# Attention of an attention and mixture-of-experts kernel: half-tiles in two banks against whole tiles in four

## The edit

The attention loop is rebuilt. A step now is a whole tile: products of 128 x 1024, three buffers of them in place of six halves, sums in four banks (two tiles of two banks), four steps for a group in place of eight. The projections go tile by tile through one bank in place of two tiles through two; the sums of k and the output projection share one bank (`CO`), and so do the inverse norm and the layer norm's means and variances, which move from SBUF to PSUM. ScalarE now forms the inverse norm as exp(-ln(norm + eps)), in place of an addition and a reciprocal on VectorE. Some small operands of the routing move to PSUM too. TensorE's program sums tile 0 of the next group at the end of an iteration; the layer norm is split, so that ScalarE applies it later than it forms its factors; the logits of a group, and the later parts of its routing, come one iteration later. Expert and output stages keep their work, with other banks.

```diff
-    PF = 6
+    PF = 3
...
-        QKV = banks("QKV", 2)
-        CUM = banks("CUM", 2)
-        CK = banks("CK")
-        OP = banks("OP")
+        QKV = banks("QKV")
+        CUM = banks("CUM", 4)
+        CO = banks("CO")
...
+        rnrm = CO[:, 0:TILES * HEADS]
+        mv = CO[:, 0:2 * TILES * 2].rearrange("p (n j s) -> p n j s", n=2, s=2)
+        at = GT // 2
+        rev, l2 = (LG[:, at + n * BT * E:at + (n + 1) * BT * E].rearrange("p (t e) -> p t e", e=E) for n in (0, 1))
+        at += 2 * BT * E
+        m1, rtot = LG[:, at:at + BT], LG[:, at + BT:at + 2 * BT]
...
+            def project(g, j):
+                q = TILES * g + j
                 pe.wait_ge(S["xT_s"], g + 1)
-                wait(pe, S["exv_d"], 2 * (2 * g + b))
-                wait(pe, S["qk_d"], 2 * g + b)
-                for j in (0, 1):
-                    dst = QKV[:, j * GT:j * GT + 3 * C]
-                    t = 2 * b + j
-                    mm(dst, xT[:, t * P:(t + 1) * P], wqkv[:], start=True, stop=False)
-                    last = mm(dst, ones_r[:], bias[:, 0:3 * C], start=False, stop=True)
-                last.then_inc(S["qkv_p"], 1)
+                wait(pe, S["exv_d"], 2 * q)
+                wait(pe, S["qk_d"], q)
+                mm(QKV[:, 0:3 * C], xT[:, g % 2, j * P:(j + 1) * P], wqkv[:], start=True, stop=False)
+                mm(QKV[:, 0:3 * C], ones_r[:], bias[:, 0:3 * C], start=False, stop=True).then_inc(S["qkv_p"], 1)
...
-            def cumulate(g, i):
-                h = 8 * g + i
-                pe.wait_ge(S["pr_d"], h + 1)
-                wait(pe, S["ap_d"], h - 1)
-                second = (i // 2) % 2 == 1
-                dst = CUM[:, h % 2 * GT:(h % 2 + 1) * GT]
-                last = mm(dst, tri[:], pf[:, h % PF, :], start=True, stop=not second)
-                if second:
-                    last = mm(dst, ones[:], pf[:, (h - 2) % PF, :], start=False, stop=True)
+            def cumulate(g, j):
+                m = TILES * g + j
+                pe.wait_ge(S["pr_d"], m + 1)
+                wait(pe, S["ap_d"], m - 1)
+                for h in (0, 1):
+                    dst = CUM[:, (2 * (m % 2) + h) * GT:(2 * (m % 2) + h + 1) * GT]
+                    last = mm(dst, tri[:], pf[:, m % PF, h * GT:(h + 1) * GT], start=True, stop=j % 2 == 0)
+                    if j % 2 == 1:
+                        last = mm(dst, ones[:], pf[:, (m - 1) % PF, h * GT:(h + 1) * GT], start=False, stop=True)
                 last.then_inc(S["cum_p"], 1)
...
+            for u in range(-2, G + 3):
+                g, n, f, t, s = pair(u), pair(u + 1), pair(u + 2), pair(u - 1), pair(u - 2)
+                k = ENDS.get(u - 3)
+                if g is not None:
+                    cumulate(g, 1)
+                if t is not None:
+                    transpose_ctx(t)
+                if n is not None:
+                    project(n, 1)
+                if k is not None:
+                    rank_of(k)
+
+                if t is not None:
+                    out_project(t)
+                if g is not None:
+                    cumulate(g, 2)
+                if n is not None:
+                    project(n, 2)
+                if f is not None:
+                    transpose_x(f)
+                if s is not None:
+                    logits(s)
+
+                if g is not None:
+                    cumulate(g, 3)
+                if n is not None:
+                    project(n, 3)
+
+                if n is not None:
+                    cumulate(n, 0)
+                    cumulate_k(n)
+                if f is not None:
+                    project(f, 0)
+                if t is not None:
+                    transpose_x1(t)
...
+            def inverse_norm(g):
+                act.wait_ge(S["nrm_d"], g + 1)
+                wait(act, S["rn_d"], g)
+                nc.scalar.activation(lnn[:], nrm[:], ACT.Ln, bias=c_epsn[:]).then_inc(S["lnn_d"], 1)
+                act.wait_ge(S["lnn_d"], g + 1)
+                wait(act, S["qs_d"], g)
+                nc.scalar.activation(rnrm, lnn[:], ACT.Exp, scale=-1.0).then_inc(S["rn_d"], 1)
...
+            for u in range(-2, G + 3):
+                g, n, f, t, s = pair(u), pair(u + 1), pair(u + 2), pair(u - 1), pair(u - 2)
+                k = ENDS.get(u - 3)
+                if k is not None:
+                    nt = BATCHES[k][1] * TILES
+                    act.wait_ge(S["rt"], RT * k + RT_A + 3)
+                    nc.scalar.activation(ed[:, 0:nt], dlt[:, 0:nt], ACT.Exp).then_inc(S["ede_d"], 1)
+                if t is not None:
+                    ctx_out(t)
+                if n is not None:
+                    exp_v(n, 1)
+
+                if n is not None:
+                    exp_v(n, 2)
+                if f is not None:
+                    x_out(f)
+                if t is not None:
+                    layernorm_1(t)
+                if s is not None:
+                    logits_out(s)
+
+                if n is not None:
+                    exp_v(n, 3)
+                if t is not None:
+                    x1_apply(t)
+                    x1_again(t)
...
-                ts(nrm_e[:], nrm[:], EPS_NORM, None, ALU.add).then_inc(S["nrme_d"], 1)
             def norm_c(g):
-                dve.wait_ge(S["nrme_d"], g + 1)
-                wait(dve, S["qs_d"], g)
-                nc.vector.reciprocal(rnrm[:], nrm_e[:]).then_inc(S["rn_d"], 1)
...
+                   rnrm.rearrange("p (j h o) -> p j h o", o=1, h=HEADS).to_broadcast([P, TILES, HEADS, D]),
                    ALU.mult).then_inc(S["qs_d"], 1)
...
-            def apply_q(g, i):
-                h, j, side = 8 * g + i, i // 2, i % 2
-                dve.wait_ge(S["cum_p"], h + 1)
+            def apply_q(g, j):
+                m = TILES * g + j
+                dve.wait_ge(S["cum_p"], m + 1)
                 dve.wait_ge(S["qs_d"], g + 1)
-                wait(dve, S["ctx_d"], h - 2)
-                q = qs[:, g % 2, j, side * 64:side * 64 + 64].rearrange("p (h o d) -> p h o d", o=1, d=D)
-                tt(zz[:, h % 3, :].rearrange("p (h e d) -> p h e d", e=D, d=D),
-                   CUM[:, h % 2 * GT:(h % 2 + 1) * GT].rearrange("p (h e d) -> p h e d", e=D, d=D),
-                   q.to_broadcast([P, HEADS // 2, D, D]), ALU.mult).then_inc(S["ap_d"], 1)
-
-            def contract(g, i):
-                h, j, side = 8 * g + i, i // 2, i % 2
-                dve.wait_ge(S["ap_d"], h + 1)
+                wait(dve, S["ctx_d"], m - 1)
+                tt(zz[:, m % 2].rearrange("p (h e d) -> p h e d", e=D, d=D),
+                   CUM[:, m % 2 * OUTER:(m % 2 + 1) * OUTER].rearrange("p (h e d) -> p h e d", e=D, d=D),
+                   qs[:, g % 2, j, :].rearrange("p (h o d) -> p h o d", o=1, d=D).to_broadcast([P, HEADS, D, D]),
+                   ALU.mult).then_inc(S["ap_d"], 1)
...
+            for u in range(-2, G + 3):
+                g, n, f, t = pair(u), pair(u + 1), pair(u + 2), pair(u - 1)
+                k = ENDS.get(u - 3)
+                if g is not None:
+                    apply_q(g, 0)
+                    contract(g, 0)
+                if n is not None:
+                    features(n, 1)
+                if k is not None:
+                    tails(k)
+                    slots(k)
+
+                if g is not None:
+                    apply_q(g, 1)
+                    contract(g, 1)
+                if n is not None:
+                    features(n, 2)
+                if t is not None:
+                    residual_1(t)
+
+                if g is not None:
+                    apply_q(g, 2)
+                if t is not None:
+                    shift_1(t)
+                if g is not None:
+                    contract(g, 2)
+                if n is not None:
+                    features(n, 3)
                 k = ENDS.get(u - 2)
+                if k is not None:
+                    choose(k)
+
+                if g is not None:
+                    apply_q(g, 3)
+                if n is not None:
+                    norm_a(n)
+                    norm_b(n)
+                if g is not None:
+                    contract(g, 3)
+                if k is not None:
+                    weigh_and_count(k)
+                if f is not None:
+                    features(f, 0)
+                if n is not None:
+                    norm_c(n)
...
-                    if k < NB and 8 * g + i >= 8 * (sum(BATCHES[k]) + 2):
-                        scatter(k, sent)
-                        sent += 1
-                        if sent == 2 * TILES * BATCHES[k][1]:
-                            k, sent = k + 1, 0
+                for j in range(TILES):
+                    product(g, j)
+                    for _ in range(2):
+                        if k < NB and TILES * g + j > TILES * (sum(BATCHES[k]) + 3):
```

More of the change, by code:

```diff
@@ L17 @@
 D = P // HEADS
-HALF = P // 2 * D
+OUTER = P * D
 EPS_NORM = 1e-6
@@ L301, in transpose_x @@
                 pe.wait_ge(x_in[g % XB], 16 * (g // XB + 1))
```

(136 more changed lines are left out.)

84 lines of the change are left out of this document (41 added, 43 removed).

## The computation

```python
qkv = x @ w_qkv.T + b_qkv
q, k, v = split(qkv, 3)                      # 16 heads of D = 8
q_prime, k_prime = elu(q) + 1, elu(k) + 1
kv_cumsum = cumsum(einsum('bhtd,bhte->bhtde', k_prime, v), axis=2)
context = einsum('bhtd,bhtde->bhte', q_prime, kv_cumsum)
norm = einsum('bhtd,bhtd->bht', q_prime, cumsum(k_prime, axis=2))
out = context / (norm + 1e-6)
x = layernorm(x + out @ w_out.T + b_out)
weights, indices = top_k(softmax(x @ router), 2); w = softmax(weights)
x = layernorm(x + sum over the 2 experts of w * ((silu(x @ gate) * (x @ up)) @ down))
```

## The kernel as it stood

| | |
|---|---|
| time, median of 3 | 756.79 us (756.53 to 760.57) |
| profiled execution: its own time, span | 760.6 us, 758.9 us |
| TensorE busy, share of the span | 555.7 us, 73% |
| VectorE | 479.4 us, 63% |
| GpSimd | 448.1 us, 59% |
| ScalarE | 218.1 us, 29% |
| mean granted TensorE clock | 0.862 |
| chain that ended last | PE 30%, POOL 25%, DVE 18%, issue 15%, DMA 5%, ACT 4% |

### Profiler output for the unedited kernel

One profiled execution on the slowest core, in us unless ns is written; L12 is line 12 of the kernel. 1 busy time (PEld: TensorE's weight loads), 2 busy tenths in 40 slices (PEclk: granted clock), 3 DMA queues, 4 the chain that ended last, 5 costly groups with the idle time before them and its releaser, 6 DMA issues.

```text
span 758.9 us, 8962 instructions
## 1 busy us (share of the span) xinstructions
PE 555.7 (73%) x2408; PEld 375.6 (49%) x2408; DVE 479.4 (63%) x1140; ACT 218.1 (29%) x476; POOL 448.1 (59%) x454
## 2 busy tenths in 40 slices
PE   4977879688787987797786740599999999990000
PEld 2444435344444544454443440488888888890000
DVE  1786697768786977966887751255555555550755
ACT  2142222222222132222222220133333333330565
POOL 3442438739557667386396475067777777775331
PEclk9998999879998897987997655699999999995555
DMA  7002301002201011221010017357777776733685
GB/s 235 0 16 118 119 14 37 31 21 85 84 30 42 18 32 39 93 66 36 12 32 21 25 53 231 129 193 243 246 226 235 230 247 230 225 128 117 194 238 150
DMA packets 49461, 85.79 MB, mean 113 GB/s; under 512 B 7106, under 2 KB 31684, under 8 KB 49284
## 3 DMA queue, kind: packets, MB, share of 16 engines
q1 hardware_dynamic: 40196, 65.40, 26.9%
q0 software_dynamic: 9088, 18.76, 7.2%
q10 hardware_dynamic: 128, 1.07, 0.5%
HBM read 54.07 MB, written 34.30 MB: 116 GB/s over the span
## 4 chain that ended last, share of the span: by engine, by line
PE 30%; POOL 25%; DVE 18%; issue 15%; DMA 5%; ACT 4%; DVEq 1%; SPq 0%; POOLq 0%; ACTq 0%
POOL ytok L994 20%; PE CUM L333 10%; PE CUM L335 6%; PE QKV L314 5%; DVE ctxt L639 4%; POOL disp L921 4%; DMA pf<-ytok 3%; ACT x L498 2%; DVE qs L620 2%; PE OP L354 2%; DVE stats L649 2%; PE TX L361 2%; DVE nb L660 1%; ACT xin L582 1%; DVE r L645 1%
## 5 line engine op out<-in xcount | busy, mean ns | idle before, releaser
L910 POOL TENSOR_TENSOR pf<-qk,v 128x512 f32<-128x512 f32 x128 | 137.5, 1079 | 116.9 <-PE CUM L335 103.6
L994 POOL DMA_INDIRECT ytok<-yo,xt x156 | 151.2, 970 | 75.1 <-issue 46.9
L333 PE MATMUL CUM<-pf,tri 128*128 128x512 f32 x256 | 143.9, 654 | 2.1 <-DVE zz L631 2.1
L631 DVE TENSOR_TENSOR zz<-CUM,qs 128x512 f32<-128x512 f32 x128 | 87.8, 686 | 87.3 <-PE CUM L335 76.9
L921 POOL DMA_INDIRECT disp<-x,slot x64 | 65.7, 1026 | 61.4 <-DVE slot L758 49.9
L866 DVE TENSOR_TENSOR raw<-CUM,raw 128x512 f32<-128x512 f32 x78 | 53.9, 692 | 60.8 <-PE CUM L432 60.8
L639 DVE TENSOR_REDUCE ctxt<-zz 128x64 f32<-128x512 f32 x128 | 86.2, 674 | 0.0
L570 ACT ACTIVATE raw<-QKV 128x512 f32<-128x512 f32 x78 | 46.7, 599 | 108.3 <-PE QKV L432 90.2
L335 PE MATMUL CUM<-pf,ones 128*128 128x512 f32 x128 | 75.1, 671 | 0.0
L921 POOL DMA_INDIRECT disp<-x1b,slot x64 | 65.4, 1022 | 12.8 <-issue 12.6
L314 PE MATMUL QKV<-wqkv,xT 128*128 128x384 f32 x128 | 59.3, 548 | 15.3 <-DVE qk L596 14.4
(11 more groups left out here) (155 smaller groups left out, 1022.4 us busy)
## 6 DMA issues: line engine op xcount, KB each, us to landing
split<-wpk SPq DMA_DIRECT2D x39, 640.0 KB
xt<-disp SPq DMA_DIRECT2D x39, 260.0 KB, 4.1
pf<-ytok SPq DMA_DIRECT2D x16, 512.0 KB, 4.5
xin<-x SPq DMA_DIRECT2D x16, 256.0 KB, 2.9
wpk<-split SPq DMA_DIRECT2D x1, 4096.0 KB, 11.4
out<-xin SPq DMA_DIRECT2D x16, 256.0 KB, 2.5
ytok<-yo,xt POOLq DMA_INDIRECT x156
fill<-raw SPq DMA_DIRECT2D x2, 1040.0 KB, 6.3
```

Source lines behind the costliest of these rows:

```text
L333: last = mm(dst, tri[:], pf[:, h % PF, :], start=True, stop=not second)
L631: tt(zz[:, h % 3, :].rearrange("p (h e d) -> p h e d", e=D, d=D), CUM[:, h % 2 * GT:(h % 2 + 1) * GT].rearrange("p (h e d) -> p h e d", e= ...
L910: gtt(pf[:, h % PF, :].rearrange("p (h e d) -> p h e d", e=D, d=D), k4.to_broadcast(shape), v4.to_broadcast(shape), ALU.mult).then_inc(S[" ...
L994: nc.gpsimd.indirect_dma_start(ytok, bass.IndirectOffsetOnAxis(xt[:, b % XTB, j, DST_COL:DST_COL + 1].bitcast(U32), 0), yo[:, b % YB, j, : ...
```

## On the chip

Faster: a run takes 9.8% less time than it did.

The kernel after takes 686.21 us (685.09 to 688.04, 4 runs) against 758.2 us (756.53 to 760.57) of the kernel before beside it: ratio 0.9024, 95% interval 0.8979 to 0.907. The forecast was 692 us. The profiled execution has a span of 683.3 us and a mean granted clock of 0.892.

The account below looks back on a forecast made before the run. The prediction took TensorE to bound the attention loop, on a serial path with the last scatters and the expert and output stages. From 756.8 us, 75 us saved and 10 us added gave 692 us, range 668 to 732.

Parts of the forecast that it names:

- the loop falls by 4.7 us per group, 75 us in all: Attention loop: a group falls from 25.9 to 21.2 us, 16 x 4.7 = 75 us saved.
- TensorE at a full clock would need 19.5 us per group and waits of 1.7 us would stay: Attention loop: TensorE's 21.6 us per group becomes 19.5 us at full clock; with 1.7 us of waits, 21.2 us.
- wait for each other over half-tiles in two banks: Attention loop before: neither TensorE (21.6 us per group) nor VectorE (19.8 us) is full; they wait for each other.
- the scaling of q and the shift fall to about 0.7 and 0.2 us: VectorE in the loop: with one operand in PSUM, scaling falls from 2.26 to 0.7 us, shift from 0.97 to 0.2.
- VectorE's total of some 17 us: Attention loop: VectorE falls from 19.8 to some 17 us per group, losing eight fixed costs, an addition and a reciprocal.
- later slots and the start cost 10 us: Start and final scatters: slots of the batch before last come an iteration part later; 10 us added there and at the start.
- the expert and output stages are hardly touched: After the last scatters: the expert and output stages, on the serial path to the end, hardly change; no size given.
- one bank for projections could hold TensorE and give 785 us: Attention loop, strongest slower case: four round trips per group, two holding TensorE; 27 us per group, 785 us; slower had 0.09.

## Review

### Why the prediction was right

The main cause: TensorE's queue, which bounds the attention loop, is held far less. Over six groups in the middle of the loop its idle time fell from 4.3 to 1.7 us per group, and at a granted clock of 1.00 in place of 0.88 the same matmuls were busy 19.0 in place of 22.0 us per group. Together that is 5.6 us of 26.3 us per group. Over all 15 groups the idle time gave 2.8 us and the busy time 2.1 us of the 4.9 us saved per group. The two hang together: in the kernel before, the clock was at its lower level behind TensorE's longest waits. The kernel took 686.2 us in place of 758.2 us, ratio 0.9024 (0.8979 to 0.907).

Three parts of the change each carry some of it, as runs with one of them undone or done alone show:

- A second tile of sums. With the new order but two banks, TensorE waited 11 us per group for VectorE to read a bank, and the kernel took 896 to 914 us.
- The place of the transposes of x1. With them moved ahead of the next sums, and all else as after, TensorE waited 2.3 us per group for the layer norm and the kernel took 712.5 us, 3.6% more by the ratios to the kernel before.
- The operands in PSUM. With them back in SBUF, VectorE was busy 20.5 in place of 18.5 us per group, TensorE waited 2.2 us per group for VectorE to read the sums, and the kernel took 701.6 us, 1.9% more by the ratios. In the old loop the move alone gave 3.5%.

They don't add up one by one: in the old loop, with half-tiles in two banks, the later transposes gave 2.7%, with GpSimd freed from its wait for the slots 3.8%, and with the operands moved too 4.4%. Each wait taken away brought up the next, and the loop stayed at 24.3 us per group over six groups (23.2 over all 15) with TensorE at a clock of 0.92. What remains to the change, 5.6% of the time, comes from its other parts together. Not separated is what part of that is due to the longer instructions (a product of a whole tile takes 1.22 us, two halves 1.37 us), what to the inverse norm on ScalarE (VectorE spent 1.6 us per group on it in that last run), what to the projections tile by tile, and what to the buffers and the order: four banks were not tried under the old order.

The prediction's steps:

- That the loop falls by 4.7 us per group, 75 us in all. Measured 4.9 us, 73.4 us between the first and the last scaling of q in the two traces: right.
- That TensorE at a full clock would need 19.5 us per group and waits of 1.7 us would stay. Measured 19.0 and 1.7 us over six groups, 18.9 and 1.8 us over all 15: right. Why the clock would be full the prediction did not say; that part was luck.
- That the engines "wait for each other over half-tiles in two banks". That was not what held TensorE in the kernel before: over six groups it waited 20.2 us for the applied layer norm, 4.2 us for the banks of the projections and 1.5 us for the context, and for a bank of sums not at all. The prediction named the layer norm only beside it. VectorE did wait 31.2 us for sums over six groups; with the transposes of x1 later, all else as before, 23.4 us of it stayed, so the layer norm's hold was only a part of the cause. The wrong reason did no harm, because the forecast is added up from TensorE's own work and not from what it waited for. Two banks become the limit only under the new order.
- That the scaling of q and the shift fall to about 0.7 and 0.2 us. Measured 0.68 and 0.15 us: right. VectorE's total of some 17 us came out at 18.5 us per group: a copy of the routing, once in two groups, took 1.85 us in place of 0.195 us beside GpSimd's product, and the features of q and k, which now come tile by tile, took 4 x 0.415 in place of 2 x 0.676 us.
- That later slots and the start cost 10 us. The start cost 3.6 us; from the last scaling of q to the landing of the last scatter the kernel after was 2.5 us faster: the scatters of the last slots began 20.2 us behind that scaling in place of 21.2 us, and the last one landed in 5.4 in place of 6.8 us. This term was too large by about 9 us, and it is the main reason why the time lies below the 692 us forecast.
- That the expert and output stages are hardly touched. TensorE was busy 200.1 us there in both traces; they took 281.4 in place of 284.9 us, and no run shows why.
- That one bank for projections could hold TensorE and give 785 us. Over six groups the wait for it did grow, from 0.7 to 1.1 us per group, and stayed there.

### What to carry to other kernels

Where each engine takes its work in a fixed order, look first at which instruction the busiest queue stands at, and whether what it waits for can be used a little later; one removed wait is worth its length only when the next in line is further off, so free the queues together. Buffers buy the freedom to order the programs; here the order that needs them was 17% slower than the old kernel without them. Count the clock as well: here the busy time of the same matmuls fell by 2.1 us per group over the loop, nearly as much as the idle time (2.8 us).

### What the runs showed of the hardware

TensorE's granted clock fell behind long waits of its queue. In the kernel before, the transposes of x1 had waited 2.6 us up to 270.30 us and 4.2 us up to 294.20 us; behind them came (start us, us, what):

```profile
270.30 0.66 PE TX L361 x4
270.96 0.86 PE CUM L333 x2
...
294.20 1.12 PE TX L361 x4
295.32 1.71 PE CUM L333 x2
```

The same two sums took twice as long behind the longer wait, at a granted clock of 0.50 in place of 1.00; of its two levels, 1.2 and 2.4 GHz, that is the lower. From 180 to 420 us of that trace the clock was 0.50 or 0.51 in the 3 us behind each of the five waits of 3.5 to 4.2 us at these transposes, and 1.00 behind three of the four waits of 2.6 us. In six groups of the kernel after, with no wait above 2.2 us, it was 1.00 throughout; with two banks and the new order, where waits went up to 5.0 us, its mean was 0.78.

A small VectorE instruction whose input and output lie in SBUF can last as long as GpSimd's product beside it. In the kernel after, around 234 us (start us, us, engine, line):

```profile
233.91 1.94 POOL L955 TENSOR_TENSOR pf<-qk,v 128x1024 f32<-128x1024 f32 x1 [0.90 <-PE CUM L337]
234.06 1.85 DVE L757 COPY run<-run 128x64 f32<-128x64 f32 x1
235.82 0.41 DVE L635 SCALAR_TENSOR_TENSOR qk<-ex,QKV 128x256 f32<-128x256 f32 x1
```

The copy began 0.15 us after the product and ended with it; TensorE then waited 2.2 us for the `qk` behind it. In the kernel before the copy took 0.195 us. The Trainium skill ("SBUF — State Buffer", section "SBUF: two separate sides") says that VectorE's second pair of ports is shared with GpSimd under an exclusive lock, held for a whole instruction. The trace agrees: the copy ended 0.06 us after the product (235.91 and 235.85 us). That a longer product makes such a meeting dearer is not shown: beside half-tile products of 1.07 us a small instruction of the routing (`slot_f<-top,rank`, 0.175 us in the kernel before) took 1.72 us in the old loop with its operands moved and its transposes and scatters later. It began 0.6 us before a product and ended with it.
